# Loading ku and vu in quarters and splitting the first four value groups into two parts of 256 columns

## The chip, the cores and the metric

The kernel runs on all 8 cores of one Trainium2 chip, one batch element on each core, with its own copy of the weights. The cores do not talk to each other. The metric is the device time in microseconds (us) of the slowest core; the time shown for a kernel is the median of its runs. Each core has a matrix engine (TensorE, PE in the tables; its weight loads stand apart as PEld), a vector engine (VectorE, DVE), a scalar engine (ScalarE, ACT), GpSimd (POOL) and SyncE (SP), which only issues transfers here. Transfers run on 16 DMA engines per core.

## The reference

Each core gets 512 tokens of 128 features. The block is a layer norm, an attention with a lookahead term, a layer norm and a residual sum, and then a mixture of 15 experts and a shared one. What matters here is the start:

```
qkvs = (layernorm(x) @ w_qkv)                # [512, 6 * 8 * 128]
qu, ku, vu, qc, kc, vc = six matrices of 1024 columns (8 heads of 128)
quku = (qu * scale) @ ku.T                   # per head
la   = where(causal, 0, sigmoid(quku))
su   = la (in blocks of 128 keys) @ vu
scores = (qc * scale) @ kc.T - silu(su);  p = softmax(scores);  o = p @ vc
x1 = x + layernorm(o @ w_out);  out = x1 + layernorm(moe(layernorm(x1)))
```

## The kernel before

The order of all work is written out by hand, one list per engine; an engine runs its list in order and waits on semaphores. The host passes w_qkv as one array of 128 rows and 6144 columns; a block of 1024 columns is one of the six matrices.

**Transfers.** SP issues in a row: x (256 KB), the left halves (512 columns) of ku and vu as one transfer of 512 KB (L359, semaphore `w_vu`), the right halves as another (L360, `w_vu_right`), then qu, q, k and v whole (L362, 512 KB each, into `vp_mid`, `vp_last` and `w2`), and w_out and the first expert weights. In the work buffer ku and vu lie side by side.

**Token side.** VectorE normalises x in two halves of two tiles (`xn`). TensorE turns each half (L873), ScalarE makes the high part of the turned tokens, `xn_hi` (L1134), VectorE the rest, `xn_lo` (L1243). A few matmuls on zeros (`warm`, L863) stand between.

**Value groups.** vu is needed as x @ W_vu. A product is made of three matmuls into one PSUM bank: tokens high by weights high (L560), tokens low by weights high (L568), tokens high by weights low (L571). A group is one token tile (4 of them) by one half of the columns (512): groups 0 to 3 are the left half, 4 to 7 the right. The weight's high part `wu_hi` is a copy in a shorter format, of which ScalarE makes 256 columns of each half (L1128) and VectorE the other 256 (L1572); VectorE makes the low part `wu_lo` of a half in one instruction of 512 columns (L1243).

**Turned weights.** `turn_weights(k)` turns four blocks of 128 columns of a weight (L838): k = 0 and 1 are the left and right halves of ku, 2 and 3 those of qu, 4 and 5 of q, and so on. ScalarE and VectorE move them out of PSUM, and products of turned weights follow (L854).

**The stretch that is changed.** TensorE runs `turn_weights(0)`, the four L560 of groups 0 to 3, the rests of groups 0 and 1, `turn_weights(1)`, the rests of groups 2 and 3, then groups 4, 5 and 6 whole, `turn_weights(2)` and (3), group 7, and so on. ScalarE runs `turned_high(0)`, its part of the left `wu_hi`, `turned_high(1)`, two whole copies of the turned tokens, its part of the right `wu_hi`, and then the moves out of PSUM. VectorE moves groups 1 and 3 out of PSUM (L1250), with one half of the turned ku between them (L1543); `turn_weights(2)` writes into the bank of group 3 and waits for that move.

Of the kernel before, what the change touches and what calls it, by code (L numbers as in the profile page):

```python
# [23 lines left out]
NT = S // P  # L24
# [145 lines left out]
def castle_moe(nc, x, w_qkv, w_out, router_w, router_b, s_w1, s_b1, s_w2, s_b2, e_w1, e_b1, e_w2, e_b2, out):  # L170
    ALU, ACT, AX = mybir.AluOpType, mybir.ActivationFunctionType, mybir.AxisListType
    ctx = ExitStack()
    with ctx:
# [104 lines left out]
        def value_place(k):  # L278

            return (k % 4, k // 4) if k < 8 else (k % 8 // 2, k % 2)  # L280

        def columns(half):
            return slice(half * 512, half * 512 + 512)

        def value_bank(k):
            return bank[VALUE_BANK[k]]

# [6 lines left out]
            stats_made mv_made var_made rstd_made att_normed x1_ready x1n_ready yt_made yhi_made ylo_made y_joined  # L294
            logits_made logits_shifted gates_exped route_step cw_ready
            cwt_made cwt_moved bias_made bias_moved hid_made hid_ready ye_made ye_added ye_weighed shared_added shared_joined ffn_normed ffn_centred result_ready tile_ready last_ye last_root last_rstd eps_made""".split()
        s = {n: ctx.enter_context(nc.semaphore(n)) for n in names + ["w_vu_right"] + ["w_" + n for n in QKVS]}

        def p_blocks(dst, src, u, slots):

# [54 lines left out]
        def _(sp):  # L355
            sp.dma_start(x_in[:, :, :], xv).then_inc(s["x_loaded"], 16)
            pair = work[:, 5 * 1024:7 * 1024].rearrange("p (m n) -> p m n", m=2)
            pair_in = w_qkv[:, QKVS["ku"] * 1024:(QKVS["vu"] + 1) * 1024].rearrange("p (m n) -> p m n", m=2)
            sp.dma_start(pair[:, :, columns(0)], pair_in[:, :, columns(0)]).then_inc(s["w_vu"], 16)  # L359
            sp.dma_start(pair[:, :, columns(1)], pair_in[:, :, columns(1)]).then_inc(s["w_vu_right"], 16)  # L360
            for n in order[1:]:
                sp.dma_start(w_raw[n], w_qkv[:, QKVS[n] * 1024:(QKVS[n] + 1) * 1024]).then_inc(s["w_" + n], 16)  # L362
# [158 lines left out]
        def _(pe):  # L521
# [29 lines left out]
            def value_high(k):  # L551

                t, half = value_place(k)

                pe.wait_ge(s["xhi_made"], t // HALF_TILES + 1)
                if value_bank(k) in XT_BANK:
                    pe.wait_ge(s["xt_moved"], XT_BANK.index(value_bank(k)) + 1)
                pe.wait_ge(s["wu_hi_made"], half + 1)
                pe.wait_ge(s["wu_hi_v"], half + 1)
                mm(value_bank(k)[:, :], xn_hi[:, tile(t)], wu_hi[:, columns(half)], start=True, stop=False)  # L560

            def value_rest(k):

                t, half = value_place(k)
                c = columns(half)

                pe.wait_ge(s["xlo_made"], t // HALF_TILES + 1)
                mm(value_bank(k)[:, :], xn_lo[:, tile(t)], wu_hi[:, c], start=False, stop=False)  # L568

                pe.wait_ge(s["wu_lo_made"], half + 1)  # L570
                mm(value_bank(k)[:, :], xn_hi[:, tile(t)], wu_lo[:, c], start=False, stop=True).then_inc(s["val_made"], 1)  # L571

            def wait_values(k):
# [250 lines left out]
            def turn_weights(k):  # L824

                m, half = k // 2, k % 2

                pe.wait_ge(s["w_" + order[m] if m else "w_vu_right" if half else "w_vu"], 16)
                if k >= 4:

                    pe.wait_ge(s["wt_moved_a" if k % 2 == 0 else "wt_moved_v"], (k - 4) // 2 + 1)
                elif 4 + k in VALUE_BANK[:8]:
                    wait_values(VALUE_BANK.index(4 + k))
                if bank[4 + k % 4] is XT_BANK[1]:
                    pe.wait_ge(s["xt_moved"], 2)
# [32 lines left out]
            for n, (lo, hi) in enumerate(HALVES):  # L868
# [4 lines left out]
                    last = nc.tensor.transpose(XT_BANK[n][:, tile(t)], xn[:, t, :], ident[:, :])  # L873
                last.then_inc(s["xt_made"], 1)
            warm(KEEP_WARM[2])
            turn_weights(0)
            for k in range(4):
                value_high(k)
            value_rest(0)
            value_rest(1)  # L880
            turn_weights(1)
            value_rest(2)
            value_rest(3)
            for k in range(4, 7):
                value_group(k)
            turn_weights(2)
# [52 lines left out]
        def _(act):  # L939
# [183 lines left out]

            def value_weights_high(half):

                act.wait_ge(s["w_vu_right" if half else "w_vu"], 16)
                c = slice(half * 512, half * 512 + 256)
                a(wu_hi[:, c], w_raw["vu"][:, c], ACT.Copy).then_inc(s["wu_hi_made"], 1)  # L1128

            def turned_high(n):  # L1130
# [11 lines left out]
                a(xn_t[:, t], XT_BANK[n][:, t], ACT.Copy).then_inc(s["xt_moved"], 1)  # L1142

            turned_high(0)
            value_weights_high(0)
            turned_high(1)
            turned_whole(0)
            turned_whole(1)
            value_weights_high(1)
# [41 lines left out]
        def _(dve):  # L1191
# [376 lines left out]
            def value_weights_high(half):  # L1568

                dve.wait_ge(s["w_vu_right" if half else "w_vu"], 16)  # L1570
                c = slice(half * 512 + 256, half * 512 + 512)
                v.tensor_copy(wu_hi[:, c], w_raw["vu"][:, c]).then_inc(s["wu_hi_v"], 1)  # L1572

            def value_weights_low(half):

                dve.wait_ge(s["wu_hi_made"], half + 1)
                dve.wait_ge(s["wu_hi_v"], half + 1)
                c = columns(half)
                low_part(wu_lo[:, c], w_raw["vu"][:, c], wu_hi[:, c]).then_inc(s["wu_lo_made"], 1)

            value_weights_high(0)
            turned_low(0)
            value_weights_low(0)
            turned_low(1)
            value_weights_high(1)
            value_weights_low(1)
            move_values(1)
            move_weights(1)
            move_values(3)
# [51 lines left out]
```

## Time and profile before

| | us |
|---|---|
| median of 3 runs | 128.88 (128.87 to 129.01) |
| the profiled execution, device time | 129.27 |
| its slowest core, first to last instruction (core 1) | 127.5 |
| spans of the 8 cores | 126.5 to 127.5 |
| TensorE busy on the slowest core | 120.2 (94%) |
| VectorE busy | 94.3 (74%) |
| ScalarE busy | 88.6 (69%) |
| GpSimd busy | 49.2 (39%) |

The profile shows one execution, core by core. Times count from a core's first instruction. A line number is that of the kernel printed above. The time of 129.27 is 1.77 above the longest span; what lies around the span is not in the trace. The eight cores run the same program on other data, so where two cores differ, they differ in when their transfers landed.

### The profile page before, as it was taken

To read this page: it belongs to the slowest core of one execution; us is meant where nothing else is said; L and a number is where in the kernel's file an instruction comes from. 1 tells how busy PE (TensorE), PEld (TensorE's weight loads), DVE (VectorE), ACT (ScalarE), POOL (GpSimd) and SP (SyncE) were. 2 spreads that over 40 slices of the span, in tenths; PEclk is the share of its full clock that TensorE was granted. 3 is DMA by queue.
4 is the path that set the end of the run, shared out by engine and by line. 5 is a ranking of instruction groups with operands and counts; after the bars stand their busy time and mean duration, and the time that the engine had idled before them with its cause. 6 is when DMAs were issued, how large, how long until landed. Compare 5 with 4: busy or idle time off the path is not lost.

```text
span 127.5 us, 2657 instructions; the slowest of 8 cores (126.5 to 127.5 us)
## 1 busy us (share of the span) xinstructions
PE 120.2 (94%) x909; PEld 113.7 (89%) x909; DVE 94.3 (74%) x317; ACT 88.6 (69%) x236; POOL 49.2 (39%) x84
## 2 busy tenths in 40 slices
PE   6898999999999999999999999999999999999950
PEld 6776899988989999999999989999899999999940
DVE  0764767576896989586887799899773687964993
ACT  4046555687689899889895876965957865798510
POOL 6400000070235547384737474526600274248200
PEclk9999999999999999999999999999999999999999
DMA  3899995190000000000000000000000000001001
GB/s 92 207 209 283 308 303 163 34 294 12 3 8 0 0 0 5 0 0 0 0 5 3 0 0 3 0 5 3 0 0 0 5 0 0 0 0 44 5 0 41
DMA packets 7773, 6.49 MB, mean 51 GB/s; under 512 B 560, under 2 KB 6736, under 8 KB 7760
## 3 DMA queue, kind: packets, MB, share of 16 engines
q1 hardware_dynamic: 7616, 6.26, 18.1%
q8 instruction: 7, 0.11, 0.4%
q10 hardware_dynamic: 144, 0.07, 0.2%
q14 instruction: 6, 0.05, 0.1%
HBM read 6.06 MB, written 0.26 MB: 50 GB/s over the span
## 4 chain that ended last, share of the span: by engine, by line
PE 81%; DMA 7%; DVE 6%; ACT 2%; issue 1%; SPq 1%; POOL 1%; DVEq 0%
PE bank L525 14%; PE bank L527 14%; PE bank L526 14%; PE bank L805 10%; DMA work<-in_w_qkv 7%; PE bank L642 6%; PE bank L611 6%; PE bank L854 4%; PE bank L838 3%; PE bank L658 2%; PE bank L599 1%; PE bank L621 1%; DVE work L1299 1%; DVE late L1472 1%; PE bank L571 1%; PE bank L568 1%
## 5 line engine op out<-in xcount | busy, mean ns | idle before, releaser
L986 ACT ACTIVATE work<-work,neg_max 128x512 f32<-128x512 f32 (+3 forms) x32 | 17.7, 555 | 8.3 <-DVE neg_max L1299 8.3
L438 POOL TENSOR_SCALAR work<-work,row_inv 128x512 f32<-128x512 f32 (+3 forms) x32 | 16.9, 533 | 16.8 <-DVE row_inv L1307 16.8
L1060 ACT ACTIVATE vu<-bank,b 128x256 f32<-128x256 f32 x32 | 14.1, 475 | 4.5 <-PE bank L527 4.4
L805 PE MATMUL bank<-w,vu 128*128 128x128 f32 x116 | 16.4, 276 | 0.0
L1299 DVE CUSTOM_DVE_ANT_0 work<-bank,work 128x512 f32<-128x512 f32 (+3 forms) x32 | 14.9, 482 | 1.8 <-POOL work L429 1.5
L805 PEld LDWEIGHTS bank<-w,vu 128*128 128x128 f32 x116 | 14.7, 191 | 0.1
L1472 DVE SCALAR_TENSOR_TENSOR late<-bank,qu_t,late 128x128 f32<-128x128 f32 x40 | 11.6, 345 | 3.2 <-PE bank L805 3.1
L1243 DVE TENSOR_TENSOR p_lo<-bank,p_hi 128x384 fp32r<-128x384 f32 (+2 forms) x26 | 12.2, 492 | 1.1 <-ACT p_hi L998 1.0
L642 PE MATMUL bank<-ident,work 128*128 128x128 f32 x80 | 11.9, 275 | 0.1
L998 ACT ACTIVATE p_hi<-bank 128x384 fp32r<-128x384 f32 (+2 forms) x26 | 10.8, 456 | 0.5 <-PE bank L642 0.3
L423 POOL TENSOR_TENSOR rstd<-var_eps,half_power 128x2 f32<-128x2 f32 x7 | 4.9, 702 | 15.7 <-DVE var_eps L1217 15.5
L525 PE MATMUL bank<-qu_hi,w_lo 128*128 128x256 f32 x32 | 10.8, 339 | 0.0
L429 POOL TENSOR_SCALAR_AFFINE_SELECT work<-work 128x512 f32<-128x512 f32 x8 | 5.1, 637 | 13.0 <-DVE work L1290 13.0
L497 POOL MEMSET work<- 128x3072 f32 x1 | 2.7, 2665 | 18.9 <-PE bank L854 18.9
L642 PEld LDWEIGHTS bank<-ident,work 128*128 128x128 f32 x80 | 9.3, 142 | 0.7 <-POOL work L438 0.3
L525 PE MATMUL bank<-p_hi,vp_lo 128*128 128x256 f32 (+2 forms) x30 | 9.7, 322 | 0.0
L525 PE MATMUL bank<-xn_hi,q_lo 128*128 128x512 f32 (+2 forms) x24 | 9.4, 390 | 0.0
L526 PE MATMUL bank<-qu_lo,w_hi 128*128 128x256 f32 x32 | 9.0, 280 | 0.0
L527 PE MATMUL bank<-qu_hi,w_hi 128*128 128x256 f32 x32 | 8.9, 279 | 0.0
L527 PE MATMUL bank<-p_hi,vp_hi 128*128 128x256 f32 (+2 forms) x30 | 8.8, 293 | 0.0
L526 PE MATMUL bank<-p_lo,vp_hi 128*128 128x256 f32 (+2 forms) x30 | 8.8, 292 | 0.0
L611 PE MATMUL bank<-vu,work 128*128 128x128 f32 x64 | 8.4, 274 | 0.0
(177 smaller groups left out, 372.0 us busy)
## 6 DMA issues: line engine op xcount, KB each, us to landing
work<-in_w_qkv SPq DMA_DIRECT2D x2, 512.0 KB, 7.9
w<-in_w_qkv SPq DMA_DIRECT2D x2, 512.0 KB, 12.8
late<-in_eW SPq DMA_DIRECT2D x1, 960.0 KB
w<-in_eW SPq DMA_DIRECT2D x1, 960.0 KB
vp_mid<-in_w_qkv SPq DMA_DIRECT2D x1, 512.0 KB, 11.6
vp_last<-in_w_qkv SPq DMA_DIRECT2D x1, 512.0 KB, 12.4
late<-in_w_out SPq DMA_DIRECT2D x1, 512.0 KB, 13.0
x_in<-in_x SPq DMA_DIRECT2D x1, 256.0 KB, 3.0
```

Source lines behind the costliest of these rows:

```text
L438: g.tensor_scalar(probs(u, c), probs(u, c), row_inv[:, c:c + 1], 1.0, ALU.mult, ALU.mult).then_inc(s["row_normed"], 1)
L525: mm(dst, a_lo, c_hi, start=start, stop=False, skip_group_check=skip)
L526: mm(dst, a_hi, c_lo, start=False, stop=False, skip_group_check=skip)
L527: return mm(dst, a_hi, c_hi, start=False, stop=stop, skip_group_check=skip)
L611: last = mm(b_la[:, tile(c)], la_t[:, c, :], vu[:, t, h * D:(h + 1) * D], start=True, stop=True)
L642: last = nc.tensor.transpose(p_bank(u, g)[:, at:at + P], probs(u, c)[:, tile(j)], ident[:, :])
L805: last = mm(YE_BANK[k % len(YE_BANK)][:, tile(t)], hidden[:, e, tile(t)], w2[:, e, :], start=True, stop=True)
L986: a(probs(u, c), probs(u, c), ACT.Exp, bias=neg_max[:, c:c + 1], scale=-1.0, accum_out=row_sum[:, c:c + 1]).then_inc(s["row_exped"], 1)
L1060: a(hidden[:, e, 0:w], HID_BANK[k % len(HID_BANK)][:, 0:w], ACT.Relu, bias=b1[:, e:e + 1]).then_inc(s["hid_ready"], 1)
L1243: return v.tensor_tensor(dst, src, hi.bitcast(F32), ALU.subtract)
L1299: v.tensor_tensor_reduce(out=probs(u, c), in0=row_place(u, n), in1=neg_silu[u % 2][:, c, S - w:S], scale=-1.0, scalar=BIG, op0=ALU.add, op ...
L1472: last = v.scalar_tensor_tensor(ffn[:, t, :], made, weight, ffn[:, t, :], ALU.mult, ALU.add)
```

## The change

The left halves of ku and vu come in two transfers of 256 columns of each (256 KB a transfer), with semaphores `w_vu` and `w_vu_second`; the right halves stay one transfer. Of the left half VectorE makes `wu_hi` of the first quarter and ScalarE that of the second (before, the other way round), and `wu_lo` is made in two instructions of 256 columns. Groups 0 to 3 are made in two parts of 256 columns of the same PSUM bank: all three matmuls of the first part for all four tiles come ahead of `turn_weights(0)`, the second part behind it, and that of tiles 2 and 3 behind `turn_weights(1)`. ScalarE makes `turned_high(1)` ahead of its part of the left `wu_hi`.

```diff
             pair_in = w_qkv[:, QKVS["ku"] * 1024:(QKVS["vu"] + 1) * 1024].rearrange("p (m n) -> p m n", m=2)
-            sp.dma_start(pair[:, :, columns(0)], pair_in[:, :, columns(0)]).then_inc(s["w_vu"], 16)
+            for q, landed in enumerate(("w_vu", "w_vu_second")):
+                sp.dma_start(pair[:, :, quarter_columns(q)], pair_in[:, :, quarter_columns(q)]).then_inc(s[landed], 16)
             sp.dma_start(pair[:, :, columns(1)], pair_in[:, :, columns(1)]).then_inc(s["w_vu_right"], 16)
...
+            def quarter_high(t, q):
+
+                assert value_bank(t) not in XT_BANK
+                c = quarter_columns(q)
+
+                pe.wait_ge(s["xhi_made"], t // HALF_TILES + 1)
+                pe.wait_ge(s["wu_hi_made"] if q else s["wu_hi_v"], 1)
+                mm(value_bank(t)[:, c], xn_hi[:, tile(t)], wu_hi[:, c], start=True, stop=False)
+
+            def quarter_tokens_low(t, q):
+
+                c = quarter_columns(q)
+
+                pe.wait_ge(s["xlo_made"], t // HALF_TILES + 1)
+                mm(value_bank(t)[:, c], xn_lo[:, tile(t)], wu_hi[:, c], start=False, stop=False)
+
+            def quarter_weights_low(t, q):
+
+                c = quarter_columns(q)
+
+                pe.wait_ge(s["wu_lo_made"], q + 1)
+                last = mm(value_bank(t)[:, c], xn_hi[:, tile(t)], wu_lo[:, c], start=False, stop=True)
+                if q:
+                    last.then_inc(s["val_made"], 1)
...
-                pe.wait_ge(s["w_" + order[m] if m else "w_vu_right" if half else "w_vu"], 16)
+                pe.wait_ge(s["w_" + order[m] if m else "w_vu_right" if half else "w_vu_second"], 16)
...
             warm(KEEP_WARM[2])
+            for t in range(NT):
+                quarter_high(t, 0)
+            for lo, hi in HALVES:
+                for t in range(lo, hi):
+                    quarter_tokens_low(t, 0)
+                for t in range(lo, hi):
+                    quarter_weights_low(t, 0)
             turn_weights(0)
-            for k in range(4):
-                value_high(k)
-            value_rest(0)
-            value_rest(1)
+            for t in range(NT):
+                quarter_high(t, 1)
+            for t in range(HALF_TILES):
+                quarter_tokens_low(t, 1)
+                quarter_weights_low(t, 1)
             turn_weights(1)
-            value_rest(2)
-            value_rest(3)
+            for t in range(HALF_TILES, NT):
+                quarter_tokens_low(t, 1)
+                quarter_weights_low(t, 1)
             for k in range(4, 7):
                 value_group(k)
...
-                act.wait_ge(s["w_vu_right" if half else "w_vu"], 16)
-                c = slice(half * 512, half * 512 + 256)
+                act.wait_ge(s["w_vu_right" if half else "w_vu_second"], 16)
+                c = quarter_columns(2 if half else 1)
                 a(wu_hi[:, c], w_raw["vu"][:, c], ACT.Copy).then_inc(s["wu_hi_made"], 1)
...
             turned_high(0)
+            turned_high(1)
             value_weights_high(0)
-            turned_high(1)
             turned_whole(0)
...
                 dve.wait_ge(s["w_vu_right" if half else "w_vu"], 16)
-                c = slice(half * 512 + 256, half * 512 + 512)
+                c = quarter_columns(3 if half else 0)
                 v.tensor_copy(wu_hi[:, c], w_raw["vu"][:, c]).then_inc(s["wu_hi_v"], 1)
...
             value_weights_high(0)
             turned_low(0)
-            value_weights_low(0)
+            value_weights_low(quarter_columns(0), "wu_hi_v", 1)
             turned_low(1)
+            value_weights_low(quarter_columns(1), "wu_hi_made", 1)
             value_weights_high(1)
-            value_weights_low(1)
+
+            dve.wait_ge(s["wu_hi_v"], 2)
+            value_weights_low(columns(1), "wu_hi_made", 2)
             move_values(1)
```

On TensorE, from the last zero matmul ahead of the value work to the first matmul of group 4, the order before is (`work` is the raw ku, `wu` the parts of W_vu, `bank` a PSUM bank):

```order
L863 MATMUL bank<-p_last 128x128
L838 MATMUL bank<-ident,work 128x128 x4
L560 MATMUL bank<-wu_hi,xn_hi 128x512 x4
L568 MATMUL bank<-wu_hi,xn_lo 128x512
L571 MATMUL bank<-wu_lo,xn_hi 128x512
L568 MATMUL bank<-wu_hi,xn_lo 128x512
L571 MATMUL bank<-wu_lo,xn_hi 128x512
L838 MATMUL bank<-ident,work 128x128 x4
L568 MATMUL bank<-wu_hi,xn_lo 128x512
```

Behind the second L838 stand four matmuls of 512 columns, the one shown and three more like it, before group 4 begins with its L560.

With the change the same stretch of TensorE begins so (L893 is the zero matmul, L574, L581 and L588 are the three matmuls of a quarter, L868 is `turn_weights`):

```order
L893 MATMUL bank<-p_last 128x128
L574 MATMUL bank<-wu_hi,xn_hi 128x256 x4
L581 MATMUL bank<-wu_hi,xn_lo 128x256 x2
L588 MATMUL bank<-wu_lo,xn_hi 128x256 x2
L581 MATMUL bank<-wu_hi,xn_lo 128x256 x2
L588 MATMUL bank<-wu_lo,xn_hi 128x256 x2
L868 MATMUL bank<-ident,work 128x128 x4
L574 MATMUL bank<-wu_hi,xn_hi 128x256 x4
L581 MATMUL bank<-wu_hi,xn_lo 128x256
L588 MATMUL bank<-wu_lo,xn_hi 128x256
```

Twelve matmuls of 256 columns now stand ahead of the first turn of ku, and behind its second turn stand four of 256 columns where four of 512 stood.

On VectorE, from the normalising of x to the first move of a group, the order before is:

```order
L1227 TENSOR_SCALAR xn<-x_in,mv,rstd 128x128 x4
L1572 CAST wu_hi<-work 128x256
L1243 TENSOR_TENSOR xn_lo<-bank,xn_hi 128x256
L1243 TENSOR_TENSOR wu_lo<-work,wu_hi 128x512
L1243 TENSOR_TENSOR xn_lo<-bank,xn_hi 128x256
L1572 CAST wu_hi<-work 128x256
L1243 TENSOR_TENSOR wu_lo<-work,wu_hi 128x512
L1250 COPY vu<-bank 128x512
```

With the change it is:

```order
L1266 TENSOR_SCALAR xn<-x_in,mv,rstd 128x128 x4
L1611 CAST wu_hi<-work 128x256
L1282 TENSOR_TENSOR xn_lo<-bank,xn_hi 128x256
L1282 TENSOR_TENSOR wu_lo<-work,wu_hi 128x256
L1282 TENSOR_TENSOR xn_lo<-bank,xn_hi 128x256
L1282 TENSOR_TENSOR wu_lo<-work,wu_hi 128x256
L1611 CAST wu_hi<-work 128x256
L1282 TENSOR_TENSOR wu_lo<-work,wu_hi 128x512
```

The one `wu_lo` of 512 columns has become two of 256, the second behind the second `xn_lo`; what follows the second cast is as before.

## Rows read from the trace of the kernel before

**Rows 1.** All cores: span and granted clock.
```profile
core 0: 126.6 us, clock 1.000
core 1: 127.5 us, clock 0.999
...
core 4: 126.5 us, clock 0.991
...
core 7: 127.0 us, clock 0.989
```

**Rows 2.** The page's chain that ended last, by engine: core 1, share of span.
```profile
PE 81%; DMA 7%; DVE 6%; ACT 2%; issue 1%; SPq 1%; POOL 1%; DVEq 0%
```

**Rows 3.** Chain in order of time, core 1: start us, us, what.
```profile
1.83 9.22 DMA work<-in_w_qkv
...
12.68 0.23 PE bank L560
...
92.78 0.12 PE bank L525
...
93.84 0.12 PE bank L525
```

**Rows 4.** Timeline of TensorE, core 1: start us, us, engine, line, operation, [idle before].
```profile
7.29 0.39 PE L863 MATMUL bank<-p_last 128*128 128x128 f32 x2
7.98 0.66 PE L838 MATMUL bank<-ident,work 128*128 128x128 f32 x4 [0.30 <-DMA work<-in_w_qkv]
...
11.09 0.66 PE L838 MATMUL bank<-ident,work 128*128 128x128 f32 x4 [0.53 <-DMA work<-in_w_qkv]
...
12.52 0.39 PE L560 MATMUL bank<-wu_hi,xn_hi 128*128 128x512 f32 x1
...
14.58 1.03 PE L838 MATMUL bank<-ident,vp_mid 128*128 128x128 f32 x8
```

**Rows 5.** Timeline of TensorE, core 0.
```profile
7.50 0.38 PE L873 MATMUL bank<-ident,xn 128*128 128x128 f32 x2
...
7.94 0.60 PE L838 MATMUL bank<-ident,work 128*128 128x128 f32 x4
...
11.60 0.39 PE L560 MATMUL bank<-wu_hi,xn_hi 128*128 128x512 f32 x1
```

**Rows 6.** Timeline of TensorE, core 7.
```profile
8.21 0.66 PE L838 MATMUL bank<-ident,work 128*128 128x128 f32 x4 [0.54 <-DMA work<-in_w_qkv]
...
12.01 0.39 PE L560 MATMUL bank<-wu_hi,xn_hi 128*128 128x512 f32 x1
```

**Rows 7.** Timeline of ScalarE, core 0: the first half of `xn_hi`.
```profile
7.06 0.38 ACT L1134 ACTIVATE xn_hi<-bank 128x256 fp32r<-128x256 f32 x1 [4.98 <-PE bank L873]
```

**Rows 8.** Timeline of VectorE, core 1.
```profile
3.82 0.49 DVE L1202 BATCH_NORM_STATS2 stats<-x_in 128x6 f32<-128x128 f32 x2 [2.77 <-DMA x_in<-in_x]
...
6.36 0.60 DVE L1227 TENSOR_SCALAR xn<-x_in,mv,rstd 128x128 f32<-128x128 f32 x2 [0.19 <-POOL rstd L423]
...
8.17 0.42 DVE L1243 TENSOR_TENSOR xn_lo<-bank,xn_hi 128x256 fp32r<-128x256 f32 x1
...
13.33 1.45 DVE L1250 COPY vu<-bank 128x512 f32<-128x512 f32 x2
```

**Rows 9.** DMA of core 1 in 6.5:7.5 and 16:17: packets, MB, share of 16 engines.
```profile
q1 hardware_dynamic: 84, 0.17, 90.1%
...
q1 hardware_dynamic: 507, 0.30, 100.0%
```

**Rows 10.** Timeline of SP, core 1, and landing times of the page's transfers.
```profile
2.33 0.47 SPq L362 DMA_DIRECT2D vp_mid<-in_w_qkv  x1
2.84 0.57 SPq L362 DMA_DIRECT2D vp_last<-in_w_qkv  x1
...
vp_mid<-in_w_qkv SPq DMA_DIRECT2D x1, 512.0 KB, 11.6
vp_last<-in_w_qkv SPq DMA_DIRECT2D x1, 512.0 KB, 12.4
```

More of the change, by code:

```diff
@@ L283, in columns, with quarter_columns @@
             return slice(half * 512, half * 512 + 512)
+        def quarter_columns(q):
+            return slice(q * 256, q * 256 + 256)
         def value_bank(k):
@@ L296, in castle_moe @@
             cwt_made cwt_moved bias_made bias_moved hid_made hid_ready ye_made ye_added ye_weighed shared_added shared_joined ffn_normed ffn_centred result_ready tile_ready last_ye last_root last_rstd eps_made""".split()
-        s = {n: ctx.enter_context(nc.semaphore(n)) for n in names + ["w_vu_right"] + ["w_" + n for n in QKVS]}
+        s = {n: ctx.enter_context(nc.semaphore(n)) for n in names + ["w_vu_second", "w_vu_right"] + ["w_" + n for n in QKVS]}
         def p_blocks(dst, src, u, slots):
@@ L553, in value_high @@
                 t, half = value_place(k)
+                assert half == 1
                 pe.wait_ge(s["xhi_made"], t // HALF_TILES + 1)
@@ L557, in value_high @@
                     pe.wait_ge(s["xt_moved"], XT_BANK.index(value_bank(k)) + 1)
-                pe.wait_ge(s["wu_hi_made"], half + 1)
-                pe.wait_ge(s["wu_hi_v"], half + 1)
+                pe.wait_ge(s["wu_hi_made"], 2)
+                pe.wait_ge(s["wu_hi_v"], 2)
                 mm(value_bank(k)[:, :], xn_hi[:, tile(t)], wu_hi[:, columns(half)], start=True, stop=False)
+            def quarter_high(t, q):
[14 more added lines that the diff above has]
+                    last.then_inc(s["val_made"], 1)
             def value_rest(k):
@@ L568, in value_rest @@
                 mm(value_bank(k)[:, :], xn_lo[:, tile(t)], wu_hi[:, c], start=False, stop=False)
-                pe.wait_ge(s["wu_lo_made"], half + 1)
+                pe.wait_ge(s["wu_lo_made"], 3)
                 mm(value_bank(k)[:, :], xn_hi[:, tile(t)], wu_lo[:, c], start=False, stop=True).then_inc(s["val_made"], 1)
@@ L1570, in value_weights_high, with value_weights_low @@
                 dve.wait_ge(s["w_vu_right" if half else "w_vu"], 16)
-                c = slice(half * 512 + 256, half * 512 + 512)
+                c = quarter_columns(3 if half else 0)
                 v.tensor_copy(wu_hi[:, c], w_raw["vu"][:, c]).then_inc(s["wu_hi_v"], 1)
[L1574 to L1578, printed above, removed]
+            def value_weights_low(c, made, count):
+                dve.wait_ge(s[made], count)
                 low_part(wu_lo[:, c], w_raw["vu"][:, c], wu_hi[:, c]).then_inc(s["wu_lo_made"], 1)
```

## Prediction

> **What bounds the kernel now.** I read the views in this order: spans of the cores, chain of waits, then TensorE's timeline of the first 15 us on several cores. The spans differ by up to 1.0 us at the same granted clock, 0.99 to 1.00 [rows 1], so the cores differ in something other than arithmetic speed. The chain of the slowest core is 81% TensorE and 7% DMA [rows 2], and in order of time its DMA part is one piece: the right halves of ku and vu, issued at 1.83, land at 1.83 + 9.22 = 11.05, and TensorE starts `turn_weights(1)` at 11.09 [rows 3, 4]. From there on nearly everything is TensorE.
>
> The number to follow is the start of group 4's first matmul (L560), called S here. On core 1 it is 12.52 and the span 127.5 [rows 1, 4], on core 0 it is 11.60 and 126.6 [rows 1, 5], on core 7 it is 12.01 and 127.0 [rows 1, 6]. The difference is 115.0 on all three: what is lost before S is never caught up, and what is won there is kept, at least down to S = 11.6, and core 4 with the shortest shown span, 126.5, says about 0.1 further. So the time is the largest S of eight cores + 115.0 + the 1.77 us around the span (129.27 - 127.5).
>
> Three things set S. (a) The left landing: on core 7 TensorE waits 0.54 us for it and starts at 8.21, and S = 8.21 + 3.80 [rows 6]. (b) The right landing: on core 1 TensorE waits 0.30 for the left and 0.53 for the right, and S = 11.09 + 1.43 [rows 4]. (c) TensorE itself: core 0 starts at 7.94 without a wait and needs 11.60 - 7.94 = 3.66 [rows 5].
>
> The median of 128.88 is 0.39 below the profiled execution's 129.27. By the same 116.8 (115.0 + 1.77) it stands for S = 12.1, about what core 7 has with its span of 127.0 [rows 1, 6]. I take it that the timed runs end on such a core and not on a core as late as core 1; this is an inference, since only one execution is traced.
>
> **The change part by part.**
>
> *TensorE's amount of work.* Twelve matmuls of 512 columns at 0.23 [rows 3] become 24 of 256. One of 256 steps by 0.12 in a later stretch of the chain; nine steps lead from 92.78 to 93.84 there and give 0.118 [rows 3]. That is 24 x 0.118 - 12 x 0.23 = 2.83 - 2.76 = +0.07. The eight turns of ku stay.
>
> *The left wait goes.* The value work of the first quarter needs only the first 256 KB behind x. Transfers of one queue are worked off in order, so it lands ahead of the old left landing. Bounds: no earlier than x, at 3.82, when VectorE begins on it [rows 8]; no later than the old left landing, 8.2 on core 7 [rows 6]. I take 6 to 7, by half the bytes, and then VectorE, which is busy with `xn` until 6.36 + 0.60 = 6.96 [rows 8], casts it by 7.3 in any case. TensorE can then start when its zero matmuls end: 7.5 on core 1 (7.29 and two steps of about 0.11 [rows 4]) and 7.94 on core 0 [rows 5]. The second quarter is needed only 12 matmuls later, at 7.5 + 1.42 = 8.9 or after, and the old left landing of 8.2 covers that by 0.7.
>
> *A new wait.* Tiles 2 and 3 need `xn_hi` of the second half. Before, that copy ran behind the left landing; now it runs as soon as TensorE has turned the tokens: on core 0 the turn ends at 7.50 + 0.38 = 7.88, the copy takes 0.38 by the one before it [rows 5, 7], and ends at 8.27. TensorE has done tiles 0 and 1 by 7.94 + 0.24 = 8.18, so it waits about 0.1 to 0.15. Behind it queue only matmuls of the same stretch. The low parts come in time: an `xn_lo` of 256 columns takes 0.42 [rows 8], a `wu_lo` of 256 is costed the same, and a cast, one of each and the wait for `xn_hi` after 6.96 give the first `wu_lo` by 8.2, needed at 8.8.
>
> *Sum for cases (a) and (c).* S = start + 3.66 + 0.07 + 0.13 = start + 3.86. From 7.5 (cores 1 and 7) that is 11.4; from 7.94 (core 0) it is 11.8. Cores that waited for the left win up to 0.6; core 0, which waited for nothing, loses 0.2. The new floor is the core whose tokens come last: S = 11.8.
>
> *The right landing.* Behind it stand the same four turns, then four matmuls of 256 instead of 512: 4 x (0.23 - 0.118) = 0.45 less, S = 11.09 + 0.98 = 12.07 on core 1. What is late next there: `turn_weights(2)` needs the move of group 3, the first of the two copies that start at 13.33 and take 1.45 together, so about 14.05 [rows 8]. Without a wait TensorE would reach it at 14.58 - 0.45 = 14.13 [rows 4]; that fits, by 0.1. Its data, qu, land at 2.33 + 11.6 = 13.93 [rows 10], by 0.2. So nothing more can be had there than this 0.45.
>
> *The transfers themselves.* One more issue of about half a microsecond [rows 10] stands ahead of the right half and all that follows on SP's queue. At issue 2.33 instead of 1.83 the right half is still queued behind 768 KB, so I cost it at nothing. The left half now comes in 512 packets of 1 KB, not 256 of 2 KB; the trace has none of 1 KB. Where 512-byte packets move, 507 pass per us, 16 / 507 = 32 ns each on an engine; where the 2 KB ones move, 84 in 90.1% of 16 engines' us, 172 ns each [rows 9]. If a packet of 1 KB costs half of one of 2 KB, the delay is 0 (a gain has no reason). If each of the 256 extra packets costs as much as a whole 512-byte one, it is 256 x 32 / 16 = 0.5 us; if as much as a 2 KB one, 2.8 us. Per byte the two rows differ little (32 x 2 = 64 ns and 86 ns a KB), so bytes and not packets set the pace; I take 0.1 for the right landing.
>
> The Trainium skill's page "DMA: Bandwidth & Descriptors", Rules for kernel authors, speaks against the change: it advises against cutting one transfer in two, since both halves use the same engines, and wants small ones coalesced, each carrying a fixed cost that its section on the anatomy of a DMA puts at about 2 us. By that, taken as paid again by everything behind, core 1's S would be 14.1 and the time an estimated 2 us worse. The trace does not agree for transfers queued behind one another: qu and q, 512 KB each, land 2.84 + 12.4 - 13.93 = 1.3 us apart on core 1 [rows 10], less than such a fixed cost alone.
>
> **Sum.** For the profiled execution: core 1 goes from 12.52 to 12.07 + 0.1, the others to 11.8 or less, time 129.27 - 0.35 = 128.9. For a run of 128.88, whose last core stands at S = 12.1: 11.8 by the floor of (c), or a late right half at about the same place; 0.3 less, 128.6.
>
> **The rivals.**
> 1. *The timed runs have no DMA wait.* Their spread is 0.14 us, little for landings that differ by over 1 us between cores. If their last core is like core 0, the change adds 0.07 + 0.13 = 0.2: 129.05. For it: the small spread. Against: 0.39 us between the profiled execution and the median is about the step from core 1 to core 7 [rows 1].
> 2. *The right half is the bound and comes a little later.* With a delay of 0.3 to 0.5 the 0.45 is used up: 128.7 to 128.95, no change. For it: the chain names this landing. Against: cores 0 and 7 come from their first turn to S in 3.66 and 3.80 without a wait for it [rows 5, 6].
> 3. *Slower: 1 KB packets slow the whole queue.* Everything behind the left half shifts, the right half, qu and q too. From a delay of 0.45 on, the gain of a core bound by the right half is gone; beyond 0.65 the time is measurably worse. At a third of the upper bound, 0.9 us, core 1's S is 12.97, +0.45, and the time 129.35. For it: the stretch of 2 KB packets is the slowest per byte. Against: on the same queue 512-byte packets move 0.30 MB per us [rows 9].
> 4. *The change doesn't do what it says*: the first quarter lands with the second. Then TensorE starts later than before, as now the value work waits ahead of the turns: S = 8.2 + 0.4 + 3.86 = 12.4 on core 7, 129.2.
>
> **How the numbers follow.** Forecast 0.45: 128.6 (own range 128.2 to 128.75; the lower end is S = 11.7 on all cores). Rival 1: 0.2. Rival 2: 0.15. Rival 3: 0.12. Rival 4: 0.08. What a measurement can tell from no change is 0.2%, 0.26 us: faster is below 128.62. About half of the forecast's and a little of rival 2's own spread beyond it is slower than that line, and against it the forecast's lower part reaches well below; I give faster 0.40. Rivals 1 and 2 and the forecast's upper part are "same": 0.41. Slower, above 129.14: rival 3, most of rival 4, and a little of rival 1: 0.19. The range of 128.2 to 129.2 leaves out most of rival 3 and a tail below.
>
> **What would show it.** Right: no DMA wait of TensorE ahead of the first quarter matmul, that matmul at 7.5 to 8.0, group 4 at 11.4 to 11.8 on cores with an early right half, and 0.98 behind the right landing on others, and 115.0 from there to the end. Wrong: a right landing later than 11.1 on several cores, a wait for qu, or a first quarter that lands near 8.

## The result

The changed kernel takes 129.37 us (median of 4 runs, 129.29 to 129.57), the kernel before 128.88; the ratio is 1.0048, with an interval of 1.0032 to 1.0064. It is slower by 0.5 us by the medians and 0.6 by the ratio, where 128.6 was forecast. Executions in which one die ran at a lower clock are left out of every time, span and ratio below; they were most of the runs of four kernels (the three with a short tail, and the first with the right half 0.95 later), so those rest on few runs.

The spans of the cores after (first to last instruction, granted clock) answer to [rows 1]:

```profile
core 3: 127.3 us, clock 0.994
core 4: 127.7 us, clock 0.995
...
core 7: 126.6 us, clock 0.997
```

The granted clock is full (0.994 to 0.997 on these cores), and the chain of waits after is, as in [rows 2], almost all TensorE with one DMA piece:

```profile
PE 81%; DMA 7%; DVE 6%; ACT 2%; SPq 1%; issue 1%; POOL 1%; DVEq 0%
```

That piece is again the landing of the right halves. TensorE on core 4, the slowest (L574 is the first matmul of a quarter, L868 a turn, L565 the first matmul of group 4 and of those behind it):

```profile
11.55 0.66 PE L868 MATMUL bank<-ident,work 128*128 128x128 f32 x4 [0.48 <-DMA work<-in_w_qkv]
...
12.52 0.40 PE L565 MATMUL bank<-wu_hi,xn_hi 128*128 128x512 f32 x1
...
14.37 0.40 PE L601 MATMUL bank<-wu_lo,xn_hi 128*128 128x512 f32 x1
14.69 1.06 PE L868 MATMUL bank<-ident,vp_mid 128*128 128x128 f32 x8
```

and the landings on that core, from issue (KB each, us to landing; the right half is the one of 512 KB into `work`, issued at 2.32):

```profile
work<-in_w_qkv SPq DMA_DIRECT2D x2, 256.0 KB, 5.3
work<-in_w_qkv SPq DMA_DIRECT2D x1, 512.0 KB, 9.2
vp_mid<-in_w_qkv SPq DMA_DIRECT2D x1, 512.0 KB, 10.8
```

Read against core 1 of before [rows 3, 4]: the right half landed there at 11.05 and S followed 1.43 later, at 12.52. Now it lands at 2.32 + 9.2 = 11.5 and S follows 0.97 later, again at 12.52. What was taken out behind the landing (0.46) has been given back by a landing later by 0.45. Behind S a little more is lost: turn 2 of the weights starts at 14.69, 0.09 after the last matmul of group 6 has left the way (14.37 and its step of 0.23), and the end is 115.2 behind S, not 115.0.

On a core whose transfers are all in time the second loss is seen. Core 2, TensorE:

```profile
7.80 0.99 PE L574 MATMUL bank<-wu_hi,xn_hi 128*128 128x256 f32 x4
8.63 0.39 PE L581 MATMUL bank<-wu_hi,xn_lo 128*128 128x256 f32 x2
```

and ScalarE, which makes the parts of `xn_hi`:

```profile
7.07 0.38 ACT L1173 ACTIVATE xn_hi<-bank 128x256 fp32r<-128x256 f32 x1 [4.99 <-PE bank L903]
7.86 0.38 ACT L1173 ACTIVATE xn_hi<-bank 128x256 fp32r<-128x256 f32 x1 [0.41 <-PE bank L903]
```

Four matmuls of 256 columns, 0.47 by their step of 0.118, take 0.83: the last two wait for the copy that ends at 8.24. S is 11.83, 4.03 behind the start; on cores 1, 5, 6 and 7 it is 4.05 to 4.08. Before it was 3.66 on core 0 [rows 5].

The two profiled executions, 129.27 and 129.40, have the same largest S; the loss of the timed runs hardly shows between them. One execution has one last core, so the experiments are read by all eight spans of every run. "Mean span" is the mean over cores and runs, "last core" the mean over runs of the longest of the eight, and each ratio is to the runs of the kernel before that were taken beside that kernel:

| kernel | runs | mean span | last core | ratio to before |
|---|---|---|---|---|
| before | 93 | 126.73 | 127.21 | |
| changed | 4 | 127.02 | 127.67 | 1.0048 (1.0032 to 1.0064) |
| loads only, 1 KB packets | 5 | 127.23 | 127.84 | 1.0051 (1.0035 to 1.0067) |
| loads only, 2 KB packets | 5 | 127.49 | 128.68 | 1.0126 (1.0081 to 1.0171) |
| order only | 12 | 126.99 | 127.46 | 1.0024 (1.0001 to 1.0047) |
| later issue, nothing cut | 5 | 127.25 | 128.00 | 1.0059 (1.0039 to 1.0080) |
| right half 0.36 later | 9 | 126.83 | 127.69 | 1.0042 (1.0026 to 1.0059) |
| right half 0.95 later | 12 | 127.12 | 127.98 | 1.0050 (1.0028 to 1.0072) |
| changed, other tile order | 10 | 126.89 | 127.70 | 1.0041 (1.0013 to 1.0069) |

### The profile page after: what moved, and what is told of

Same layout as the page of the kernel before. It is cut to its first block, busy times and chain, and to the rows that moved or that the text cites. A ratio compares the mean times of both kernels' runs of the same rounds, so it can differ in the third digit from the quotient of the medians.

```text
span 127.7 us, 2686 instructions; the slowest of 8 cores (126.6 to 127.7 us)
## 1 busy us (share of the span) xinstructions
PE 121.3 (95%) x921; PEld 115.4 (90%) x921; DVE 94.4 (74%) x318; ACT 88.6 (69%) x236; POOL 49.3 (39%) x84
## 4 chain that ended last, share of the span: by engine, by line
PE 81%; DMA 7%; DVE 6%; ACT 2%; SPq 1%; issue 1%; POOL 1%; DVEq 0%
PE bank L529 14%; PE bank L531 14%; PE bank L530 14%; PE bank L835 10%; DMA work<-in_w_qkv 7%; PE bank L672 6%; PE bank L641 6%; PE bank L884 4%; PE bank L868 3%; PE bank L688 2%; PE bank L629 1%; PE bank L651 1%; DVE work L1338 1%; DVE late L1511 1%; SPq L363 1%
## 5 line engine op out<-in xcount | busy, mean ns | idle before, releaser
L1282 DVE TENSOR_TENSOR p_lo<-bank,p_hi 128x384 fp32r<-128x384 f32 (+2 forms) x26 | 12.2, 491 | 1.1 <-ACT p_hi L1037 1.0
L672 PE MATMUL bank<-ident,work 128*128 128x128 f32 x80 | 11.9, 275 | 0.1
L1037 ACT ACTIVATE p_hi<-bank 128x384 fp32r<-128x384 f32 (+2 forms) x26 | 10.8, 456 | 0.5 <-PE bank L672 0.3
L529 PE MATMUL bank<-qu_hi,w_lo 128*128 128x256 f32 x32 | 10.9, 340 | 0.0
## 6 DMA issues: line engine op xcount, KB each, us to landing
w<-in_w_qkv SPq DMA_DIRECT2D x2, 512.0 KB, 11.9
vp_mid<-in_w_qkv SPq DMA_DIRECT2D x1, 512.0 KB, 10.8
vp_last<-in_w_qkv SPq DMA_DIRECT2D x1, 512.0 KB, 11.5
late<-in_w_out SPq DMA_DIRECT2D x1, 512.0 KB, 11.5
```

The costliest lines, as they stand in the source:

```text
L529: mm(dst, a_lo, c_hi, start=start, stop=False, skip_group_check=skip)
L672: last = nc.tensor.transpose(p_bank(u, g)[:, at:at + P], probs(u, c)[:, tile(j)], ident[:, :])
L1282: return v.tensor_tensor(dst, src, hi.bitcast(F32), ALU.subtract)
```

## The experiments

Theory A: SP needs about 0.5 us for one more issue, so the right half is issued later and lands later. Theory B: the 1 KB packets slow the queue. Theory C: the new order of TensorE costs, since the turn of ku no longer covers the wait for the second half of `xn_hi`. Theory D, formed after the first four runs: it is the cut, two transfers where one was, whatever the issue times.

**Loads only, in two kinds of packets.** The kernel before with the left halves in two transfers, all readers waiting for both.

```diff
-sp.dma_start(pair[:, :, columns(0)], pair_in[:, :, columns(0)]).then_inc(s["w_vu"], 16)
+for q in range(2):
+    c = slice(q * 256, q * 256 + 256)
+    sp.dma_start(pair[:, :, c], pair_in[:, :, c]).then_inc(s["w_vu"], 16)
...
```

> The kernel before with one thing changed: the left halves of ku and vu come in the two quarter transfers (1 KB packets) of the changed kernel, but every reader waits for both, and the order of all engines is that of before. Theory A (one more issue on SP, 0.5 us ahead of the right half, puts the right landing 0.4 to 0.5 later) and theory B (1 KB packets slow the queue): right landing on average 10.3 to 10.5 us instead of 10.0, group 4 at 12.9 to 13.0 on the core with the latest one, time 129.2 to 129.4. Theory C (the new order of TensorE is what costs; the loads are harmless): 128.8 to 129.0, right landing as before.

The other cut is by matrix, `pair[:, m, columns(0)]` for m = 0 and 1, so that packets stay at 2 KB:

> The kernel before with the left half of ku and the left half of vu as two transfers of 256 KB each in 2 KB packets; every reader waits for both, order of before. It has the extra issue of 0.5 us but no 1 KB packet. Theory A (issue): as with the quarter transfers, 129.2 to 129.4, right landing 0.4 to 0.5 later than before. Theory B (packets): 128.8 to 129.0, right landing as before. Theory C (order): 128.8 to 129.0.

Measured: 1.0051 and 1.0126. The loads alone cost as much as the whole change, and with 2 KB packets more, so 1 KB packets are not the cause: theory B falls. Why the 2 KB packets cost more isn't shown. TensorE of core 0 in the first of the two, which ends last at 128.3, waits for the left half and not for the right (L840 is the turn of ku's halves there):

```profile
9.43 0.66 PE L840 MATMUL bank<-ident,work 128*128 128x128 f32 x4 [1.27 <-DMA work<-in_w_qkv]
11.85 0.60 PE L840 MATMUL bank<-ident,work 128*128 128x128 f32 x4
```

The second quarter lands at 9.4; before, the latest left half was there at 8.2 [rows 6]. All value work waits for both quarters here, while in the changed kernel twelve matmuls need the first alone. So this loss has the size of that of the changed kernel, but on this core not its place.

**Order only.** The changed kernel with the left half in one transfer again:

```diff
-for q, landed in enumerate(("w_vu", "w_vu_second")):
-    sp.dma_start(pair[:, :, quarter_columns(q)], pair_in[:, :, quarter_columns(q)]).then_inc(s[landed], 16)
+sp.dma_start(pair[:, :, columns(0)], pair_in[:, :, columns(0)]).then_inc(s["w_vu"], 16)
...
```

> The changed kernel with the left half loaded in one transfer again, as before; the order of all engines and the matmuls of 256 columns are those of the changed kernel. Theory C (order): the stretch from the first quarter matmul to group 4 takes 4.05 instead of 3.66, and now starts at the left landing of up to 8.2, so S up to 12.3 to 12.5 and 129.1 to 129.3. Theories A and B (loads): the right half lands as before (10.0 on average), 0.97 stand behind it instead of 1.43, so the cores it binds gain, and the time is 128.7 to 128.9.

Measured: 1.0024 (1.0001 to 1.0047), about 0.3 us and hardly clear of none, mean span 126.99. The order costs something without any change of the loads, half of what the loads cost, as theory C says; it doesn't gain, as A and B had said. On core 5, the slowest of the profiled execution, the value work now stands behind a cast that stands behind the landing:

```profile
8.59 0.75 PE L573 MATMUL bank<-wu_hi,xn_hi 128*128 128x256 f32 x4 [0.94 <-DVE wu_hi L1610]
...
12.41 0.39 PE L564 MATMUL bank<-wu_hi,xn_hi 128*128 128x512 f32 x1
```

ScalarE's first reader of the left half begins at 8.15 there, so S is 4.26 behind the left landing, where core 7 of before had 3.80 [rows 6]. Without an early first quarter this order is the worse one.

**A short tail.** The kernel before with the rests of groups 2 and 3 ahead of the second turn, so that nothing but the turn stands behind the right landing:

```diff
-turn_weights(1)
 value_rest(2)
 value_rest(3)
+turn_weights(1)
```

> The kernel before with the rests of groups 2 and 3 (four matmuls of 512 columns) ahead of the turn of ku's right half instead of behind it; loads as before. If the right landing bounds the time of the kernel before, a core that waits for it now has 0.5 behind it instead of 1.43, up to 0.9 less for such a core, and the other cores, whose order of work only changes places, set the time: 128.4 to 128.8. If no landing bounds the timed runs: 128.8 to 129.0, the same. If the move of group 3 or the wait for qu is late next: up to 0.3 slower.

> The kernel before with the rests of groups 2 and 3 ahead of the turn of ku's right half, once more, since few of its runs counted the first time: 128.5 to 128.7 and below the kernel before by 0.2 to 0.3 if the first ratio holds, 128.9 if it was chance.

> The kernel before with the rests of groups 2 and 3 ahead of the turn of ku's right half, and without the last zero matmul ahead of the turn of the left half. If the cores that end last are those whose left half is there before the zero matmul ends (start of 8.1 without a wait in the run of the order alone), they start up to 0.2 earlier: 128.3 to 128.6. If they wait for the left half anyway, or for qu at the end of the stretch: 128.6, no change against that run. Slower, 128.8 or more, only if the granted clock falls in the idle time.

Measured: 0.9976 (0.9953 to 0.9999), once more 0.9999 (0.9966 to 1.0032), and without the last zero matmul (`KEEP_WARM` (3, 2, 0) for (3, 2, 1)) 0.9984 (0.9963 to 1.0005), on 4, 3 and 4 runs. No gain is shown. In its two traces no core waits for the right half, and S lies between 11.18 and 11.90 on the eight cores of the second; if the last core of before is one that waits for the right half, this is the order that would help, but these runs don't settle it.

**Later issues, nothing cut.** SP waits for constants that GpSimd makes; no transfer is added.

```diff
+sp.wait_ge(s["consts_made"], 6)
 sp.dma_start(pair[:, :, columns(0)], pair_in[:, :, columns(0)]).then_inc(s["w_vu"], 16)
```

> The kernel before with nothing cut and no transfer added: SP waits for constants that GpSimd has made at about 1.6 us, so the left half is issued at about 1.75 instead of 1.29 and the right half and all behind it 0.45 later too, which are the issue times that the second quarter and the right half have in the run with the loads alone. Theory A (a transfer lands later by what its issue is later): left up to 8.7, right 0.4 later, 129.2 to 129.5. Theory D (it is the cut: two transfers in a row land later than one of the same bytes, whatever the issue times): 128.8 to 129.0, the landings as before.

Measured: 1.0059. SP of core 4, and TensorE there:

```profile
1.65 0.38 SPq L361 DMA_DIRECT2D work<-in_w_qkv  x1
2.08 0.46 SPq L362 DMA_DIRECT2D work<-in_w_qkv  x1
```

```profile
9.41 0.66 PE L840 MATMUL bank<-ident,work 128*128 128x128 f32 x4 [1.13 <-DMA work<-in_w_qkv]
```

The left half is issued 0.36 later than before and the right half 0.25 later, less than with the cut, and the loss is about that of the loads alone. So later issues by themselves are enough for a loss of this size; theory D, which said no loss, falls as the whole cause. But this core waits for the left half (another, core 3, for the right); what theory A says of the right half is the next run's question.

**The right half alone held back**, by a wait for constants 7 (issued at 2.19) or 8 (2.78) ahead of it:

```diff
 sp.dma_start(pair[:, :, columns(0)], pair_in[:, :, columns(0)]).then_inc(s["w_vu"], 16)
+sp.wait_ge(s["consts_made"], 7)
 sp.dma_start(pair[:, :, columns(1)], pair_in[:, :, columns(1)]).then_inc(s["w_vu_right"], 16)
```

> The kernel before, the left half issued at 1.29 as ever, the right half and all behind it held back on SP until GpSimd's first mask is made, so issued at about 2.2 instead of 1.83. Theory A1 (what costs is the later issue of the right half): right landing 0.4 or more later, mean span 127.1 or more instead of 126.7, 129.2 to 129.6. Theory A2 (what costs is the later issue of the left half, or of its second part; the right half has slack behind 768 KB): 128.9 to 129.0, mean span 126.7.

> As the run before it, but held until GpSimd's second mask: the right half issued at about 2.8, 0.95 later than before. Theory A1: twice the loss or more, right landing 0.9 or more later, 129.8 to 130.3. Theory A2: still 128.9 to 129.1.

> The right half held to 2.78 us once more, since only one of its runs counted. If a later issue of the right half is paid in proportion (0.36 cost 0.46 on the longest span), 0.95 costs 1.2: 130.1. If the loss has a ceiling because the right half waits behind 768 KB for most of that time: 129.4 to 129.6, as with 0.36. If the delay of 0.36 was no cause at all: 128.9.

Measured: 1.0042 (1.0026 to 1.0059) at 0.36; at 0.95 one run the first time (129.47), the second time 1.0050 (1.0028 to 1.0072). Against the runs of the kernel before that were taken beside each, the last core is 0.46 later at 0.36 and 0.70 later at 0.95, the mean span only 0.13 and 0.28: the delay meets a few cores, and those are what is timed. That a later issue of the right half costs time with nothing else changed is shown, as theory A has it. How the cost grows with the delay isn't, since the two intervals overlap. The landings don't simply move by the delay either: in the one execution traced at 0.36 the right half lands at 9.9 on average over the cores and at 11.0 at the latest, as in that of before; at 0.95 it lands at 10.1 and 11.3, and at 10.3 and 11.9. The turns of ku on core 4 in the last of these runs:

```profile
7.66 0.60 PE L840 MATMUL bank<-ident,work 128*128 128x128 f32 x4
11.94 0.66 PE L840 MATMUL bank<-ident,work 128*128 128x128 f32 x4 [1.83 <-DMA work<-in_w_qkv]
```

**The wait for the turned tokens taken away.** The changed kernel with tiles 0 and 1 done ahead of 2 and 3 in the first quarter:

```diff
-for t in range(NT):
-    quarter_high(t, 0)
 for lo, hi in HALVES:
     for t in range(lo, hi):
+        quarter_high(t, 0)
+    for t in range(lo, hi):
         quarter_tokens_low(t, 0)
```

> The changed kernel with its first-quarter matmuls of tiles 0 and 1 (all three of each) ahead of those of tiles 2 and 3; the same instructions, the same loads. If the 0.36 of TensorE's wait for the second half of the turned tokens is the rest of the loss (theory C's part): from the first quarter matmul to group 4 in 3.7 to 3.8 instead of 4.05 on cores that wait for no transfer, mean span 0.2 to 0.3 lower (126.7 to 126.8), and the time 0 to 0.2 lower than the changed kernel, since its last cores wait for the right half: 129.1 to 129.4. If the wait only moves to the next instruction: 129.3 to 129.4, mean span 127.0.

Measured: 1.0041, mean span 126.89 against 127.02, last core 127.70 against 127.67. Core 4:

```profile
7.73 0.48 PE L574 MATMUL bank<-wu_hi,xn_hi 128*128 128x256 f32 x2
...
11.52 0.39 PE L565 MATMUL bank<-wu_hi,xn_hi 128*128 128x512 f32 x1
```

The stretch is 3.79 there (3.78 to 3.95 on the four cores without a wait for a transfer), near what was expected for the wait, and the time doesn't follow: cores 1 and 7, which wait for the right half until 11.45 and 11.41, end last. So the wait of theory C is real, and taking it away doesn't change the last core.

**The cut without the later issue.** A second transfer on SP always costs an issue, so the second quarter went to ScalarE's queue, at three times:

```diff
+act.wait_ge(s["consts_made"], 8)   # none, 8 or 6: issued at 0.80, 2.78 or 1.66
+act.dma_start(pair[:, :, quarter_columns(1)], pair_in[:, :, quarter_columns(1)]).then_inc(s["w_vu_second"], 16)
...
```

At 0.80, loads only and in the changed kernel:

> The loads alone once more (order of before, all readers wait for both quarters), with the second quarter issued by ScalarE at about 0.8 us on its own queue: the cut and its 1 KB packets are there, the later issue of the right half is not. Theory A (issue): 128.7 to 129.0, the right half issued at 1.83 and landing as before, 10.0 on average. Theory D (the cut): 129.3 to 129.6 as with both quarters on SP. If the second quarter, now beside x, takes bandwidth from x: VectorE begins on x later than 3.8 to 4.4, and everything shifts by that.

> The changed kernel with its second quarter issued by ScalarE at about 0.8 us; everything else as in the changed kernel. Theory A (issue): the right half lands as before, 0.97 stand behind it, the second quarter is early; what is left is TensorE's 4.05 from the first quarter matmul: S of 11.6 to 12.1, 128.6 to 129.0. Theory D (the cut): 129.3 as the changed kernel. If x lands later because of it: slower than the changed kernel.

Measured: 1.0394 and 1.0355. The quarter goes beside x and slows it: x lands up to 8.2 after its issue, where it took 3.0 on core 1 of before. Nothing follows for A or D.

At 2.78, with the two tile orders:

> The changed kernel with its second quarter issued by ScalarE on its own queue, but only when GpSimd's second mask is made, at about 2.75 us, when x has nearly landed; so the cut is there, no issue stands between the first quarter and the right half on SP (right half issued at 1.83 as before), and x has the engines to itself. Theory A (the loss is the later issue of the right half): x lands as before (VectorE begins at 3.6 to 4.6), the last right landings are back near 10.8 to 11.1, with 0.97 behind them, so TensorE's 4.05 sets the time: longest spans 127.0 to 127.3, 128.7 to 129.0. Theory D (the cut itself, or 1 KB packets): longest spans 127.6 to 127.8, 129.3 to 129.5. If the second quarter, now later, takes the place of the right half as the last landing: TensorE waits ahead of the first turn of ku and 129.2 or more.

> As the run before it, with the matmuls of the first quarter in the tile order that does not wait for the second half of the turned tokens. Theories A and C together (issue 0.4 and TensorE's wait 0.25): 0.2 below the run before it, 128.4 to 128.8, faster than the kernel before or level with it. Theory D: 129.2 to 129.4, as the tile order alone.

Measured: 1.0647 and 1.0652. Core 0 of the first, TensorE's wait and the landings (us from issue):

```profile
15.01 1.12 PE L867 MATMUL bank<-ident,work 128*128 128x128 f32 x4 [5.03 <-DMA work<-in_w_qkv]
```

```profile
work<-in_w_qkv SPq DMA_DIRECT2D x1, 512.0 KB, 8.7
vp_mid<-in_w_qkv SPq DMA_DIRECT2D x1, 512.0 KB, 10.6
vp_last<-in_w_qkv SPq DMA_DIRECT2D x1, 512.0 KB, 11.7
...
work<-in_w_qkv ACTq DMA_DIRECT2D x1, 256.0 KB, 12.2
```

A quarter of 256 KB, alone on its queue, lands at 15.0, behind all of qu (2.33 + 10.6 = 12.9) and of q (2.85 + 11.7 = 14.5). What the two queues moved on core 0 in 2.78 to 7 and in 7 to 11 (q1 is SP's, q10 ScalarE's; packets, MB, share):

```profile
q1 hardware_dynamic: 677, 0.80, 84.9%
q10 hardware_dynamic: 1, 0.00, 0.1%
...
q1 hardware_dynamic: 234, 0.75, 81.2%
q10 hardware_dynamic: 141, 0.14, 15.9%
```

For 4 us the second queue moved one packet (x, issued at 0.79 on core 1 of before, had its first packets moved by 2.0), then 141 beside 234 of the first queue. The empty queue gave this transfer no way past what was issued earlier.

At 1.66, between the first quarter and the right half:

> The changed kernel with its second quarter issued by ScalarE at about 1.65 us (when GpSimd's constants are made), so between SP's issue of the first quarter at 1.29 and that of the right half at 1.83, which is its old time; x is 0.86 ahead. The run at 2.78 us showed a transfer landing in the order of the issues over both queues (12 us after its issue, behind qu), so this one should land where it does in the changed kernel. Theory A (issue delay): right half back at 10.0 on average and 11.1 at most, longest spans 127.0 to 127.3, 128.7 to 129.0. Theory D (the cut itself): 129.3 to 129.5. If a second queue slows x at this time too: VectorE begins on x at 4.5 or later and 130 or more.

> As the run before it, with the tile order that does not wait for the second half of the turned tokens. Theories A and C: 0.2 below it, 128.4 to 128.8. Theory D: 129.2 to 129.4.

> The loads alone (order of the kernel before, every reader waits for both quarters) with the second quarter issued by ScalarE at about 1.65 us and the right half at 1.83. Theory A: 128.8 to 129.1, mean span 126.7 to 126.8; the left half, whose last part is issued 0.36 later than before, may cost 0.1 to 0.2 of that. Theory D: 129.4 to 129.6, mean span 127.2, as the loads alone on one queue.

Measured: 1.0056, 1.0076 and 1.0276. Core 4 of the first:

```profile
work<-in_w_qkv SPq DMA_DIRECT2D x1, 512.0 KB, 8.6
...
work<-in_w_qkv ACTq DMA_DIRECT2D x1, 256.0 KB, 8.6
```

The right half, issued at 1.83 again, lands at 10.4 here, the latest of the eight cores, and at 10.0 on average over them; in the changed kernel these are 11.5 and 10.5. That goes the way theory A says, with the cut in place, and so does the second of these kernels (11.0 and 10.2, where the other tile order had 11.4 and 10.5 on one queue). But the second quarter now lands at 10.3, only 0.2 ahead of the right half, and holds up the first turn of ku in its stead. So the time says nothing between A and D; the landing speaks for A.

**What stays open.** Whether the cut has a part of its own beside the issue couldn't be separated on one queue, and two queues change more than that. The numbers leave room for it: in the changed kernel the last right landing is 0.7 to 0.8 later (worked out in the next section) for an issue 0.5 later, and in the traces its mean is 10.5 there, later than the 10.1 and 10.3 of an uncut right half issued at 2.78 (with the loads alone, cut and issued at 2.3, it is 10.1 and 10.2). Why 0.36 us of an issue at 2 us still matters at 11 us isn't shown by these traces.

The eight landings show one thing that the account above doesn't use. Among neighbouring cores (0 and 1, 2 and 3, and so on) an early right landing stands beside a late one: in the second trace with the right half 0.95 later they are at 11.3 and 9.3, 9.3 and 10.9, 11.9 and 9.4, 9.3 and 11.5, and in the changed kernel three of the four pairs lie 1.2 to 1.8 apart. And from 4 to 5 us core 1 of before moved 0.26 MB where its neighbour core 0 moved 0.08. That looks as if the transfers of two neighbours competed, and a later issue might cost the last core by widening the gap inside a pair. No run here separates this, and each kernel has one traced execution.

## Why the prediction was wrong

- *The first quarter lands early, and TensorE starts without a DMA wait:* right. The first quarter matmul starts at 7.3 to 8.0 on all eight cores.
- *The new wait, 0.13:* the mechanism was right, the size not: 0.36 on core 2. It was worked out from core 0 of before with the copy 0.06 ahead of the first matmul, which by its rows makes 0.08 where 0.13 was taken; on core 2 it begins 0.06 behind it (7.86 and 7.80), and the third matmul begins at 8.39 (8.63 less two steps), 0.15 after the copy's end, for which nothing was reckoned. The old order hid nearly all of this behind the turn of ku. The stretch was 4.03 to 4.08 instead of 3.86, and the floor 12.1 (core 1) instead of 11.8. That is the S which the forecast gave the timed runs before, so even with every transfer in time little of the forecast's gain was left. The run with the other tile order gives about 0.2 of the wait back, and shows that it isn't what sets the time.
- *The right landing, S = R + 0.98:* right, 0.97 on core 4.
- *What is late next, "fits by 0.1":* missed by about 0.1 to 0.2 on the cores with a late right half. VectorE's moves follow the right landing too, and start later with it; core 4:

```profile
13.87 1.28 DVE L1289 COPY vu<-bank 128x512 f32<-128x512 f32 x2
```

- *The extra issue, "still queued behind 768 KB, so I cost it at nothing", and 0.1 for the right landing:* this is the step that failed. With the right half alone issued 0.36 later, what was costed at nothing made the last core 0.46 later; issued 0.36 and 0.25 later, the two halves made it 0.8 later. Between the profiled executions the issue is 0.5 later with the change, and a landing 0.45 later took back the whole 0.45 that was forecast behind it. The argument took a queue for a line in which bytes are delivered in order. The trace of before says otherwise. Up to the right landing on core 1 (window 0 to 11.05: packets, MB, share):

```profile
q1 hardware_dynamic: 1252, 2.00, 76.7%
```

x, left and right are 1.31 MB. When the last of them had landed, 0.69 MB of later transfers had already been moved. So a transfer is not done when the bytes ahead of it and its own have passed; later transfers are moved while its last part is still out. The Trainium skill's page "DMA: Bandwidth & Descriptors", Queues, rings and completion order, fits this: a transfer is spread over up to 16 engines with a ring each, and completions need not come in the order of issue; the 0.69 MB agree, though the landings of x, left, right, qu and q do come in that order on all eight cores. The same section has an engine take turns between its queues packet by packet; the run at 2.78 agrees only from 7 us on, with one packet of the second queue before that. The run at 2.78 shows from the other side that the bytes ahead don't set the landing: with 256 KB less ahead of it the right half landed at 9.7 on average over the cores, against 9.9 in the kernel before and 9.7 with the order alone, where it was issued at the same time. All this shows why "queued behind 768 KB" was no reason to cost the issue at nothing; it doesn't show how the later issue becomes a later landing.
- *The rivals.* Rival 2 (the right half is the bound and comes 0.3 to 0.5 later) has the mechanism and the size, 0.45 between the profiled executions, but gave 128.7 to 128.95 for it. It and the forecast compared the timed runs with S = 12.1. In 93 runs of the kernel before the last core's span is 127.21 on average, S = 12.2; in the changed kernel 127.67, S = 12.5. Seen so, the last right landing is 0.7 to 0.8 later (12.2 - 1.43 = 10.8 at most before, 12.5 - 0.97 = 11.5 now), which is more than the 0.5 of the issue. Rival 3 had the time (129.35) and the place, everything behind the left half shifted, but its reason, packets, is wrong, so its time is luck. Rival 1 says that the timed runs have no DMA wait; that 0.36 more on the right landing made the last core 0.46 later speaks against it, and core 2 of the trace of before, with S = 12.03, waited 0.21 for the right half. But the short tail, which takes work from behind that landing, showed no gain that held (0.9976, then 0.9999 and 0.9984), so this stays open. Rival 4 didn't occur.
- *The Trainium skill's rule against cutting a transfer* ("DMA: Bandwidth & Descriptors", Rules for kernel authors) was set aside because 2 us again per transfer didn't fit. The rule's row is about two halves of the partitions, where this cut is by columns, and its 2 us (Anatomy of one DMA) are for transfers that GpSimd issues, where these are SP's. The price here is not 2 us but 0.5 to 0.6; the rule's direction was right.

## What to carry to other kernels

Where a landing is on the path, cost an added transfer by the issue time it takes from every transfer behind it, even if the queue looks full: here issues 0.25 to 0.5 us later came out as 0.5 to 0.8 us on the last of eight cores. To see whether a queue delivers in line, compare the bytes moved up to a landing with the bytes that were ahead of it. And when work is put at the head of a chain, look at which wait the old head had covered: moving the turn of ku behind twelve matmuls laid a copy of 0.38 us bare.

## What was not expected of the hardware

- Up to the landing of 1.31 MB, 2.00 MB had been moved on the same queue (core 1 of before).
- A transfer of 256 KB on an otherwise empty second queue landed 12.2 us after its issue at 2.78, behind 1 MB that was issued before it or within 0.1 us of it on the first queue; at 0.80, beside x, it made x land as late as 8.2 us after x's issue.
- Holding the right half back by 0.95 us cost the last core 0.70, by 0.36 us 0.46, with 768 KB issued ahead of it in both.
- In the second trace with 0.95, one core of each pair of neighbours had its right half by 9.3 or 9.4 and the other only at 10.9 to 11.9.
